# Opening of an eight-core transformer-block kernel: when the identity, the first transposes, the factor products and the first weight piece are placed

## The chip, the cores and the metric

The kernel runs on the 8 cores of one Trainium2 chip, the same program on every core, with two of the 16 sequences each and no exchange between cores. Cores 0 to 3 are one die, 4 to 7 the other. The time of an execution is the device time of its slowest core, in microseconds; lower is better. One execution was also recorded by the hardware profiler, which gives each core a span, from its first to its last instruction.

## The reference

A block of a network with a routed feed-forward layer, attention, and the same feed-forward layer again. Cut to what matters:

```python
# x: (16, 512, 128); E=8 experts, K=2 of them chosen for each token; H=16 heads of 64
def ffn(x):                                   # Wr (128,8), Wi (8,128,128), Wo (8,128,128)
    probs = softmax(xf @ Wr)
    topk_p, topk_i = top_k(probs, 2)
    hmix[t,k] = xf[t] @ Wi[topk_i[t,k]]
    o[t,k]    = hmix[t,k] @ Wo[topk_i[t,k]]
    return sum_k o[t,k] * topk_p[t,k]
x = x + 0.5 * ffn(layernorm(x))
x = x + attention(layernorm(x))               # causal, rotary on half of each head
x = x + 0.5 * ffn(layernorm(x))
```

## The kernel before

Each core holds its two sequences of 512 tokens as 2 x 4 tiles of 128 tokens (X). The two factors of an expert are multiplied once, M = Wi Wo (`products`), so that an expert is one 128x128 matrix; the eight of them stand side by side in two halves of 512 columns. For accuracy a product of two values is three matmuls: every operand is split into a high and a low part, the high part by a copy on ScalarE (`m_higher`, `high`, `higher`), the low part by a subtraction on VectorE (`m_lower`, `low`) or, for the attention's weights, on GpSimd (`lower_weights`).

Every engine has its own queue, written out by hand in program order, and semaphores join them. Each queue has a `prologue`, a loop over 2 sequences x 8 pairs of heads (`body`), and an `epilogue`. Only the prologue's work of the first feed-forward layer (here called the opening) concerns the change, about the first 27 us:

- SyncE and ScalarE issue the loads. SyncE: half of the first tokens, the first halves of both factors, then, once all first tokens have landed, the second halves, the rank table (used in choosing the experts), the attention's weights, the rotary tables and the rest. ScalarE: the other half of the first tokens, the identity for transposes, Wr.
- TensorE: padding matmuls on zeros (`keep_warm`), `products(0)`, the transposes of the four normalised tiles (`turn`), the router's `logits`, `products(1)`, then the experts: for each of 4 tiles and 2 halves three matmuls of 512 columns (`edge_experts`), first the lower half of all tiles, then the upper. Padding (`WARM_NORM`) bridges the time until the tokens are normalised for the attention, and their transposes follow.
- VectorE: statistics and normalising, the copy xT_full out of the transposes, M_lo(0), xT_lo, the ranking of the experts (`rank_experts`), `gates` with M_lo(1) in it, then `edge_mix`: the lower four experts of each tile are weighed by the gate and added into X, two tiles at a time; after that each tile's upper half is added and the next layer norm's statistics are taken (`tile_stats`).
- ScalarE: M_hi(0), xT_hi, the logits' copy, the exponential, M_hi(1), the high part of the attention's first weight piece, then `edge_gate`: the upper four experts of each tile, weighed, into Z. Then the other weight pieces.
- GpSimd: the inverse root of the layer norm, the low part of the first weight piece (`lower_weights(0)`, after a wait for the gates), then `edge_sum`: the sums of each tile's weighed upper experts. The inverse root for the attention's layer norm follows.

The order of tiles and halves that `edge_order` gives also sets the counts for which ScalarE and VectorE wait (`edge_count`). The same functions run once more at the kernel's end (edge 1), in the order tile by tile.

Of the kernel before, what the change touches and what calls it, by code (L numbers as in the profile page):

```python
# [23 lines left out]
QT = S // P  # L24
# [9 lines left out]
UNIT_BANKS = [0, 1, 2, 5, 6]  # L34


WARM_START = 16
WARM_FULL = 3
WARM_NORM = 31
WARM_PARTS = 6  # L40
WARM_QUERY = 4
WARM_SCORES = 7
WARM_PROBS = 1
WARM_FIRST = 3
WARM_LAST = 5
WARM_TAIL = 6

# [143 lines left out]
def build(nc, x, w_qkv, w_o, w_r, w_i, w_out, cos_q, sin_q, cos_k, sin_k, ident_d, rank_d, mask_d, out):  # L191
    outer = ExitStack()
    with outer:
# [15 lines left out]
        ident = sb("ident", [P, P])  # L209
        causal = sb("causal", [P, S])  # L210
        rank_table = sb("rank_table", [P, E + 1, E])
# [5 lines left out]
        with ExitStack() as st:  # L217
# [69 lines left out]
            EDGE_BANK = [0, 1, 2, 5, 6, 7, 3, 4]  # L287
# [42 lines left out]

            def edge_order(edge):

                return [(t, c) for c in range(2) for t in range(QT)] if edge == 0 else [(t, c) for t in range(QT) for c in range(2)]

            def edge_count(edge, t, c):
                return edge * QT * 2 + edge_order(edge).index((t, c)) + 1
# [35 lines left out]
            with nc.Block() as block:  # L372

                @block.tensor
                def _(pe):
# [14 lines left out]
                    def keep_warm(o, n):  # L390

                        for _ in range(n):
                            pe.matmul(o, zeros[:, 0:P], zeros[:, :], start=True, stop=True)  # L393
# [202 lines left out]
                    def prologue():  # L596

                        pe.wait_ge(padded, 1)
                        keep_warm(banks[:, SHARED_BANKS[0], :], WARM_START)
                        products(0)  # L600

                        pe.wait_ge(ident_in, 16)
                        turn("1", 0, 0)

                        pe.wait_ge(wr_in, 16)
                        logits("1", 0, 0, WARM_FULL)
                        products(1)
                        keep_warm(banks[:, EDGE_BANK[0], :], WARM_FIRST)
                        both_parts("1", 0, 0)

                        pe.wait_ge(m_low, 1)
                        edge_experts("1", 0, 0, (0,))

                        pe.wait_ge(m_low, 2)
                        edge_experts("1", 0, 0, (1,))

                        pe.wait_ge(edge_read_dve, 2)
                        keep_warm(banks[:, EDGE_BANK[0], :], WARM_NORM)
                        turn("", 0, 0)

                        project(0, 0, 0, ("K", "Q"), WARM_PARTS)
                        project(0, 0, 1, ("K",))
                        values(0, 0, 0)
                        keep_warm(banks[:, UNIT_BANKS[3], :], WARM_QUERY)
                        project(0, 0, 1, ("Q",))
                        keep_warm(banks[:, UNIT_BANKS[3], :], WARM_SCORES)

                        pe.wait_ge(wo_in, 16)
# [50 lines left out]
                def _(act):  # L679
# [108 lines left out]

                    def prologue():
                        act.dma_start(X[:, QT // 2:QT, :], tokens[:, QT // 2:QT, :]).then_inc(x_first_in, 16)  # L790
                        act.dma_start(ident[:, :], ident_d).then_inc(ident_in, 16)
                        act.dma_start(Wr[:, :], w_r).then_inc(wr_in, 16)
                        m_higher(0)
                        high("1", 0, 0)
                        copy_logits("1", 0, 0)
                        route_exp("1", 0, 0)
                        m_higher(1)

                        def higher(pieces):

                            for t, n in pieces:
                                piece = piece_of(t, n)
                                act.activation(piece(W_hi), piece(wn), ACT.Copy).then_inc(w_high, 1)

                        act.wait_ge(w_in, 16)
                        higher(W_PIECES[:1])
                        edge_gate("1", 0, 0)

                        act.wait_ge(wv_in, 16)
                        higher(W_PIECES[1:])  # L810
                        high("", 0, 0)
                        act.activation(rot[:, 0, 0, :], bank_of("Q", 0, 0, 0), ACT.Copy).then_inc(first_raw, 1)
                        values(0, 0, 0, True)
# [42 lines left out]
                def _(dve):  # L856
# [321 lines left out]
                    def prologue():  # L1178

                        dve.wait_ge(x_first_in, 32)  # L1180
                        norm_stats("1", 0, 0)
                        norm_apply("1", 0, 0)
                        low("1", 0, 0, lambda: m_lower(0))

                        dve.wait_ge(rank_in, 16)
                        rank_experts("1", 0, 0)
                        gates("1", 0, 0, lambda: m_lower(1))
                        edge_mix("1", 0, 0)
                        norm_stats("", 0, 0)
                        norm_apply("", 0, 0)  # L1190
                        low("", 0, 0)

                        dve.wait_ge(open_past, 1)

                        dve.wait_ge(mask_in, 16)

                        dve.wait_ge(tables_in, 64)
                        first_pair()
                        rotate(0, 0, 1, 2)

                        dve.wait_ge(x_in, 16)
# [45 lines left out]
                def _(pool):  # L1247
# [87 lines left out]
                    def prologue():  # L1335
                        pool.memset(minus_half[:, :], -0.5).then_inc(halved, 1)
                        pool.memset(zeros[:, :].bitcast(F32), 0.0).then_inc(padded, 1)  # L1337
                        pool.memset(causal[:, 0:S - P], 0.0).then_inc(open_past, 1)

                        pool.wait_ge(halved, 1)  # L1340
                        norm_rstd("1", 0, 0)

                        pool.wait_ge(gate_done, 1)
                        lower_weights(0)
                        edge_sum(0)
                        norm_rstd("", 0, 0)

                        pool.wait_ge(xn_done, norms("T", 0, 0) * QT)
                        lower_weights(1)

                        pool.wait_ge(tables_in, 64)

                        pool.wait_ge(first_raw, 1)
                        pool.tensor_tensor(rot[:, 0, 0, :], rot[:, 0, 0, :], tables[:, 0, :], ALU.mult).then_inc(first_cos, 1)
                        sum_rotated(0, 0, 1, 2)
# [35 lines left out]
                @block.sync  # L1391
                def _(sp):
                    sp.dma_start(X[:, 0:QT // 2, :], tokens[:, 0:QT // 2, :]).then_inc(x_first_in, 16)
                    sp.dma_start(wit[:, 0:HALF, :], w_i[:, 0:HALF, :]).then_inc(factors_in[0], 16)
                    sp.dma_start(woutn[:, 0:HALF, :], w_out[:, 0:HALF, :]).then_inc(factors_in[0], 16)

                    sp.wait_ge(x_first_in, 32)
                    sp.dma_start(wit[:, HALF:, :], w_i[:, HALF:, :]).then_inc(factors_in[1], 16)
                    sp.dma_start(woutn[:, HALF:, :], w_out[:, HALF:, :]).then_inc(factors_in[1], 16)
                    sp.dma_start(rank_table[:, :, :], rank_d).then_inc(rank_in, 16)  # L1400
                    w_parts = w_qkv.rearrange("d (t m) -> d t m", t=3)
                    sp.dma_start(wn[:, 0:2, :], w_parts[:, 0:2, :]).then_inc(w_in, 16)
                    for n, t in enumerate((cos_q, sin_q, cos_k, sin_k)):
                        sp.dma_start(tables[:, n, :], t).then_inc(tables_in, 16)
                    sp.dma_start(wn[:, 2, :], w_parts[:, 2, :]).then_inc(wv_in, 16)
                    sp.dma_start(causal[:, S - P:S], mask_d).then_inc(mask_in, 16)
                    sp.dma_start(WoT[:, :, :], w_o).then_inc(wo_in, 16)
                    sp.dma_start(X[:, QT:, :], tokens[:, QT:, :]).then_inc(x_in, 16)

                    o = out.rearrange("b (t p) d -> p b t d", p=P)  # L1410

                    def store(b, sh):


                        sp.wait_ge(summed, tiles("Y2", b, sh, QT - 1))
                        sp.dma_start(o[:, bass.ds(b + sh, 1), :, :], X[:, bass.ds((b + sh) * QT, QT), :].rearrange(
                            "p (a t) d -> p a t d", a=1)).then_inc(out_done, 16)

                    for b in range(B - 1):
                        store(b, 0)  # L1420
                    for t in range(0, QT, 2):

                        sp.wait_ge(edge_done, QT + t + 2)
                        sp.dma_start(o[:, B - 1, t:t + 2, :], X[:, (B - 1) * QT + t:(B - 1) * QT + t + 2, :]).then_inc(out_done, 16)

                    sp.wait_ge(out_done, 16 * (B - 1 + QT // 2))
# [48 lines left out]
```

## Time and profile before

| | before |
|---|---|
| time, median of 3 runs (lowest to highest) | 261.87 us (261.1 to 573.91) |
| time of the profiled execution | 259.5 us |
| its span, slowest core | 257.7 us |
| spans of the 8 cores | 255.6 to 257.7 us |
| TensorE matmul busy | 235.8 us, 92% of the span |
| VectorE busy | 184.9 us, 72% |
| ScalarE busy | 158.5 us, 62% |
| GpSimd busy | 125.7 us, 49% |
| chain that ended last, share of TensorE | 65% |
| the same, share of DMA | 3% |

The page's busy shares are averages over the whole span; nearly all of it is the loop over heads. The padding matmuls count as busy too. For the opening one reads the chain of waits in order of time, and the timelines of the engines in the first 28 us. In the rows, PE is TensorE (PEld its weight loads), DVE VectorE, ACT ScalarE, POOL GpSimd, SP SyncE; L with a number is a line of the kernel. The name probsT stands for the buffer that holds the factors in the opening, and "banks" for the accumulators.

### The profile page before, as it was taken

What the parts mean: (1) busy time and instruction counts of PE and PEld (TensorE: products, weight loads), DVE (VectorE), ACT (ScalarE), POOL (GpSimd) and SP (SyncE); (2) the same over time, 40 slices, a digit from 0 to 9 for tenths busy, and PEclk for the clock granted to TensorE, in tenths of its full rate; (3) what the DMA queues carried; (4) which work ended last, traced back from release to release, by engine and by line L of the source; (5) the groups of instructions that cost most, each with busy time, mean ns of one, the idle gap of its engine ahead of it and who ended that gap; (6) DMA issues with size and microseconds to landing.
All of it is one profiled execution on the core that took longest, in us unless ns stands there. A gap on an engine that the chain in (4) does not pass through costs nothing.

```text
span 257.7 us, 4465 instructions; the slowest of 8 cores (255.6 to 257.7 us)
## 1 busy us (share of the span) xinstructions
PE 235.8 (92%) x1418; PEld 157.9 (61%) x1418; DVE 184.9 (72%) x629; ACT 158.5 (62%) x488; POOL 125.7 (49%) x124
## 2 busy tenths in 40 slices
PE   7699996799999999989999999989999979999980
PEld 6488754467556757645765665555757646666760
DVE  3398589686996777976866469678486984753596
ACT  1248128468766464777668766876665758582733
POOL 2126448594669567837071609073452430404754
PEclk9999999999999999999999999999999999999997
DMA  5991000000000000000000000000000000000011
GB/s 81 304 325 53 0 0 1 0 3 1 0 4 0 0 3 1 1 3 0 3 0 0 1 3 1 0 3 0 0 4 0 0 3 1 0 4 0 0 41 41
DMA packets 4326, 5.69 MB, mean 22 GB/s; under 512 B 592, under 2 KB 2896, under 8 KB 4176
## 3 DMA queue, kind: packets, MB, share of 16 engines
q1 hardware_dynamic: 3744, 5.22, 7.1%
q8 instruction: 11, 0.18, 0.3%
q10 hardware_dynamic: 560, 0.20, 0.3%
q14 instruction: 11, 0.09, 0.1%
HBM read 4.89 MB, written 0.52 MB: 21 GB/s over the span
## 4 chain that ended last, share of the span: by engine, by line
PE 65%; DVE 17%; ACT 5%; POOL 4%; issue 4%; DMA 3%; SPq 0%; DVEq 0%; POOLq 0%; ACTq 0%
PE banks L498 14%; PE banks L532 11%; PE banks L512 11%; PE banks L393 5%; PE banks L565 5%; DVE probs L1097 4%; PE banks L386 3%; DMA probsT<-in_L_ffn_Wo_dram 3%; DVE rot L1057 3%; PE banks L474 3%; PE banks L387 3%; PE banks L388 3%; ACT probs L752 3%; PE banks L478 2%; PE banks L475 2%
## 5 line engine op out<-in xcount | busy, mean ns | idle before, releaser
L752 ACT ACTIVATE probs<-probs,negmax 128x512 f32<-128x512 f32 (+3 forms) x128 | 70.5, 554 | 27.4 <-DVE negmax L1097 27.4
L1097 DVE CUSTOM_DVE_ANT_0 probs<-banks,causal 128x512 f32<-128x512 f32 (+3 forms) x128 | 56.2, 485 | 34.9 <-PE banks L498 34.8
L1263 POOL TENSOR_TENSOR rot<-rot,tables 128x512 f32<-128x512 f32 x30 | 38.8, 1292 | 60.5 <-DVE rot L1057 59.3
L764 ACT ACTIVATE probsT<-banks 128x512 f32<-128x512 f32 (+3 forms) x128 | 47.4, 431 | 29.9 <-PE banks L512 29.8
L512 PEld LDWEIGHTS banks<-ident,probs 128*128 128x128 f32 x320 | 34.9, 141 | 29.4 <-issue 16.2
L498 PE MATMUL banks<-rot 64*128 64x512 f32 (+3 forms) x256 | 47.2, 467 | 4.6 <-ACT probsT L764 4.6
L512 PE MATMUL banks<-ident,probs 128*128 128x128 f32 x320 | 46.3, 280 | 0.0
L1267 POOL TENSOR_TENSOR rot<-rot 128x512 f32<-128x512 f32 x30 | 38.5, 1283 | 2.4
L532 PE MATMUL banks<-probsT,V 128*64 128x128 f32 (+3 forms) x256 | 38.2, 439 | 0.3 <-ACT probsT L764 0.2
L498 PEld LDWEIGHTS banks<-rot 64*128 64x128 f32 x256 | 20.8, 185 | 21.4 <-ACT probsT L764 8.8
L752 ACT ACTIVATION_READ_ACCUMULATOR probs<-probs,negmax 128x1 f32 x128 | 24.2, 189 | 0.0
L532 PEld LDWEIGHTS banks<-probsT,V 128*64 128x64 f32 x256 | 15.8, 136 | 13.6 <-issue 10.1
L393 PE MATMUL banks<-zeros 128*128 128x512 f32 x82 | 22.5, 421 | 1.3 <-POOL zeros L1337 1.3
L1281 POOL TENSOR_TENSOR Z<-Z 128x512 f32<-128x512 f32 x8 | 10.8, 1355 | 26.1 <-DVE Z L1013 25.9
L1057 DVE STREAM_SHUFFLE rot<-banks 128x512 f32<-128x512 f32 x30 | 22.1, 736 | 0.0
L1056 DVE TENSOR_TENSOR rot<-banks,tables 128x512 f32<-128x512 f32 x30 | 20.6, 687 | 1.1 <-PE banks L478 1.1
L393 PEld LDWEIGHTS banks<-zeros 128*128 128x128 f32 x82 | 16.2, 203 | 4.9 <-POOL zeros L1337 1.3
L565 PE MATMUL banks<-WoT,OT 128*128 128x128 f32 x128 | 15.7, 276 | 0.0
L565 PEld LDWEIGHTS banks<-WoT,OT 128*128 128x128 f32 x128 | 15.1, 192 | 1.0 <-issue 0.8
L474 PE MATMUL banks<-xT_hi,W_hi 128*128 128x512 f32 x32 | 15.2, 475 | 0.0
L386 PE MATMUL banks<-M_hi,xT_hi 128*128 128x512 f32 x32 | 13.7, 428 | 0.5 <-DVE xT_lo L932 0.5
L1332 POOL TENSOR_TENSOR W_lo<-wn,W_hi 128x512 fp32r<-128x512 f32 x6 | 7.7, 1289 | 11.3 <-DVE gate L997 9.6
(103 smaller groups left out, 338.5 us busy)
## 6 DMA issues: line engine op xcount, KB each, us to landing
wn<-in_L_attn_W_qkv_dram SPq DMA_DIRECT2D x1, 1024.0 KB, 8.5
probsT<-in_L_ffn_Wi_dram SPq DMA_DIRECT2D x2, 256.0 KB, 5.3
probsT<-in_L_ffn_Wo_dram SPq DMA_DIRECT2D x2, 256.0 KB, 6.6
wn<-in_L_attn_W_qkv_dram SPq DMA_DIRECT2D x1, 512.0 KB, 10.9
WoT<-in_L_attn_W_o_dram SPq DMA_DIRECT2D x1, 512.0 KB, 11.3
tables<-in_cos_q_dram SPq DMA_DIRECT2D x1, 256.0 KB, 8.3
tables<-in_sin_q_dram SPq DMA_DIRECT2D x1, 256.0 KB, 8.5
tables<-in_cos_k_dram SPq DMA_DIRECT2D x1, 256.0 KB, 8.7
```

What stands on the lines that cost most here:

```text
L393: pe.matmul(o, zeros[:, 0:P], zeros[:, :], start=True, stop=True)
L474: pe.matmul(o, W_hi[:, w, cols], xT_hi[""][:, :], start=True, stop=False)
L498: mm = pe.matmul(unit_bank(pair, u, a)[:, at:at + n], rot[OWN[a], r, 0, q], rot[OWN[a], r, 2, 0:n], start=(i == UNITS[u][0]), stop=(i == U ...
L512: mm = pe.transpose(unit_bank(pair, u, a)[:, to:to + P], probs[:, a, at:at + P], ident[:, :])
L532: mm = pe.matmul(banks[a * DK:(a + 1) * DK, O_BANK, j * P:S], V[:, j, hd * DK:(hd + 1) * DK], probsT[:, a, j, j * P:S], start=(j == QT - 1 ...
L565: mm = pe.matmul(o[:, i * P:(i + 1) * P], OT[:, p, i * P:(i + 1) * P], WoT[:, p, :], start=(p == pairs[0] and (i == 0 or last and i == QT ...
L752: ex = act.activation(probs[:, a, cols], probs[:, a, cols], ACT.Exp, scale=-1.0, bias=negmax[:, a, i:i + 1], accum_out=den[:, p % 2, i, a: ...
L764: cp = act.activation(probsT[:, a, 0:i + 1, i * P:(i + 1) * P], of.rearrange("p (j c) -> p j c", c=P), ACT.Copy)
L1057: dve.stream_shuffle(rot[:, r, n + 1, :], o, mask=swap).then_inc(shared_read_dve, 1)
L1097: mx = dve.tensor_tensor_reduce(probs[:, a, cols], unit_bank(pair, u, a)[:, at:at + (i + 1) * P], causal[:, S - (i + 1) * P:S], -1.0, 3e38 ...
L1263: pool.tensor_tensor(rot[:, r, n + 1, :], rot[:, r, n + 1, :], tables[:, n + 1, :], ALU.mult).then_inc(sin_done, 1)
L1267: pool.tensor_tensor(rot[:, r, n, :], rot[:, r, n, :], rot[:, r, n + 1, :], ALU.add).then_inc(qk_sum, 1)
```

## The change

SyncE loads the identity right behind its half of the first tokens, ahead of the factors, and no longer ScalarE; the rank table goes ahead of the second factor halves. TensorE transposes the first tiles and computes the logits ahead of both factor products, with 12 instead of 16 paddings in front; the experts go tile by tile, after both halves of M are split, with no padding ahead (it was 3) and 27 instead of 31 behind. ScalarE copies xT_hi and the logits before M_hi(0), and weighs the upper experts before it makes the high part of the first weight piece. VectorE makes M_lo(0) at the start of the gates and M_lo(1) behind them. GpSimd sums the upper experts first and makes the low part of the first weight piece after that.

```diff
-WARM_START = 16
+WARM_START = 12
-WARM_NORM = 31
+WARM_NORM = 27
-WARM_FIRST = 3
+WARM_FIRST = 0
...
             def edge_order(edge):
-                return [(t, c) for c in range(2) for t in range(QT)] if edge == 0 else [(t, c) for t in range(QT) for c in range(2)]
+                return [(t, c) for t in range(QT) for c in range(2)]
...
                         keep_warm(banks[:, SHARED_BANKS[0], :], WARM_START)
-                        products(0)
 
                         pe.wait_ge(ident_in, 16)
                         turn("1", 0, 0)
 
                         pe.wait_ge(wr_in, 16)
                         logits("1", 0, 0, WARM_FULL)
+                        products(0)
                         products(1)
+                        both_parts("1", 0, 0)
+
+                        pe.wait_ge(m_low, 2)
                         keep_warm(banks[:, EDGE_BANK[0], :], WARM_FIRST)
-                        both_parts("1", 0, 0)
-
-                        pe.wait_ge(m_low, 1)
-                        edge_experts("1", 0, 0, (0,))
-
-                        pe.wait_ge(m_low, 2)
-                        edge_experts("1", 0, 0, (1,))
+                        edge_experts("1", 0, 0)
...
                         act.dma_start(X[:, QT // 2:QT, :], tokens[:, QT // 2:QT, :]).then_inc(x_first_in, 16)
-                        act.dma_start(ident[:, :], ident_d).then_inc(ident_in, 16)
                         act.dma_start(Wr[:, :], w_r).then_inc(wr_in, 16)
-                        m_higher(0)
                         high("1", 0, 0)
                         copy_logits("1", 0, 0)
+                        m_higher(0)
                         route_exp("1", 0, 0)
                         m_higher(1)
...
+                        edge_gate("1", 0, 0)
+
                         act.wait_ge(w_in, 16)
                         higher(W_PIECES[:1])
-                        edge_gate("1", 0, 0)
...
                         norm_apply("1", 0, 0)
-                        low("1", 0, 0, lambda: m_lower(0))
+                        low("1", 0, 0)
 
                         dve.wait_ge(rank_in, 16)
                         rank_experts("1", 0, 0)
-                        gates("1", 0, 0, lambda: m_lower(1))
+                        gates("1", 0, 0, lambda: m_lower(0))
+                        m_lower(1)
                         edge_mix("1", 0, 0)
...
                         norm_rstd("1", 0, 0)
 
-                        pool.wait_ge(gate_done, 1)
+                        edge_sum(0)
                         lower_weights(0)
-                        edge_sum(0)
                         norm_rstd("", 0, 0)
...
                     sp.dma_start(X[:, 0:QT // 2, :], tokens[:, 0:QT // 2, :]).then_inc(x_first_in, 16)
+                    sp.dma_start(ident[:, :], ident_d).then_inc(ident_in, 16)
                     sp.dma_start(wit[:, 0:HALF, :], w_i[:, 0:HALF, :]).then_inc(factors_in[0], 16)
                     sp.dma_start(woutn[:, 0:HALF, :], w_out[:, 0:HALF, :]).then_inc(factors_in[0], 16)
 
                     sp.wait_ge(x_first_in, 32)
+                    sp.dma_start(rank_table[:, :, :], rank_d).then_inc(rank_in, 16)
                     sp.dma_start(wit[:, HALF:, :], w_i[:, HALF:, :]).then_inc(factors_in[1], 16)
                     sp.dma_start(woutn[:, HALF:, :], w_out[:, HALF:, :]).then_inc(factors_in[1], 16)
-                    sp.dma_start(rank_table[:, :, :], rank_d).then_inc(rank_in, 16)
```

## Rows read from the trace of the kernel before

**Rows 1.** Cores: span and mean granted TensorE clock, fastest and slowest core.
```profile
core 1: 255.6 us, clock 0.990
...
core 6: 257.7 us, clock 0.993
```

**Rows 2.** Chain that ended last, core 6: start us, us, what.
```profile
1.72 7.43 DMA probsT<-in_L_ffn_Wo_dram
...
9.20 1.16 PE banks L592 x8
```

**Rows 3.** Timeline of TensorE, cores 1 and 2: start us, us, instruction, [idle before].
```profile
7.07 1.16 PE L592 MATMUL banks<-probsT 128*128 128x128 f32 x8 [0.33 <-DMA probsT<-in_L_ffn_Wo_dram]
...
1.35 6.73 PE L393 MATMUL banks<-zeros 128*128 128x512 f32 x16 [1.35 <-POOL zeros L1337]
8.52 1.16 PE L592 MATMUL banks<-probsT 128*128 128x128 f32 x8 [0.43 <-DMA probsT<-in_L_ffn_Wo_dram]
```

**Rows 4.** Timeline of TensorE, core 6: paddings, first expert matmul, paddings behind.
```profile
1.34 5.62 PE L393 MATMUL banks<-zeros 128*128 128x512 f32 x16 [1.34 <-POOL zeros L1337]
...
13.93 0.19 PEld L386 LDWEIGHTS banks<-M_hi,xT_hi 128*128 128x128 f32 x1
...
14.16 0.39 PE L386 MATMUL banks<-M_hi,xT_hi 128*128 128x512 f32 x1
...
19.75 7.20 PE L393 MATMUL banks<-zeros 128*128 128x512 f32 x31
```

**Rows 5.** Timeline of ScalarE, core 6: the gates' tiles, and the second transposes' reader.
```profile
17.92 4.23 ACT L712 ACTIVATE Z<-banks,gate 128x128 f32<-128x128 f32 x16 [2.48 <-PE banks L388]
...
28.05 0.60 ACT L692 ACTIVATE xT_hi<-banks 128x512 fp32r<-128x512 f32 x1 [3.30 <-PE banks L406]
```

**Rows 6.** Timeline of VectorE, core 6, from the mixing of experts on.
```profile
16.66 4.23 DVE L1032 SCALAR_TENSOR_TENSOR X<-banks,gate,X 128x128 f32<-128x128 f32 x16
...
21.77 0.74 DVE L1047 TENSOR_TENSOR X<-X,Z 128x128 f32<-128x128 f32 x1 [0.50 <-POOL Z L1307]
...
23.30 0.29 DVE L1047 TENSOR_TENSOR X<-X,Z 128x128 f32<-128x128 f32 x1
...
24.46 0.29 DVE L867 BATCH_NORM_STATS2 stats<-X 128x6 f32<-128x128 f32 x1
...
26.52 1.12 DVE L918 TENSOR_SCALAR xn<-X,meanvar,rstd 128x128 f32<-128x128 f32 x4 [1.14 <-POOL rstd L1254]
```

**Rows 7.** Timeline of GpSimd, core 6: first weight piece, last two tiles' sums.
```profile
16.75 1.30 POOL L1332 TENSOR_TENSOR W_lo<-wn,W_hi 128x512 fp32r<-128x512 f32 x1 [9.64 <-DVE gate L997]
...
21.62 1.49 POOL L1302 TENSOR_TENSOR Z<-Z 128x256 f32<-128x256 f32 x2
```

**Rows 8.** Timeline of VectorE, core 6, up to the experts.
```profile
5.75 0.87 DVE L912 TENSOR_SCALAR xn<-X,meanvar 128x128 f32<-128x128 f32 x4
...
10.83 0.69 DVE L925 COPY xT_full<-banks 128x512 f32<-128x512 f32 x1 [4.21 <-PE banks L406]
...
12.97 0.19 DVE L940 TENSOR_REDUCE top<-logit 128x4 f32<-128x32 f32 x1
...
15.00 0.68 DVE L1175 TENSOR_TENSOR M_lo<-banks,M_hi 128x512 fp32r<-128x512 f32 x1
```

**Rows 9.** DMA, core 6: one issue by SP (start us, us); KB each, median us to landing.
```profile
4.71 0.44 SPq L1399 DMA_DIRECT2D probsT<-in_L_ffn_Wo_dram  x1
...
probsT<-in_L_ffn_Wi_dram SPq DMA_DIRECT2D x2, 256.0 KB, 5.3
probsT<-in_L_ffn_Wo_dram SPq DMA_DIRECT2D x2, 256.0 KB, 6.6
...
ident<-in_ident_dram ACTq DMA_DIRECT2D x1, 64.0 KB, 7.2
```

**Rows 10.** Busy us by engine (instructions) in a stretch, granted clock, DMA share, GB/s.
```profile
6.90:9.20 2.30, 0.07 (x2) 0.00 (x1) 0.00 (x0) 0.00 (x0) 0.21 (x1) 1.00 1.10 364
```

**Rows 11.** One line, core 6, whole span: duration ns min/median/max, first and last start.
```profile
L984 DVE TENSOR_TENSOR taken<-rank,rank_table x4: 191/192/1310, 15.9 to 248.3; 128x32 f32<-128x32 f32 x4
```

## The prediction before the change was run

> **What bounds the kernel now.** Read the spans of the cores first [rows 1], then the chain of waits of the slowest core, core 6 [rows 2]. The chain starts in a transfer: TensorE stands still until the first half of the second factor (w_out) has landed 7.43 us after its issue at 1.72, and only then, at 9.20, runs the eight factor products. The reader is to see that this one wait sets the kernel's end on every core. Core 1 starts the same products at 7.07, core 2 at 8.52 [rows 3]; span less that start is 255.6 - 7.07 = 248.5, 257.1 - 8.52 = 248.6 and for core 6 257.7 - 9.20 = 248.5 us. After the landing all cores do the same work in the same time, and the late landing makes the slow core.
>
> Two more stretches of the opening are set by something else. Call T the start of the first expert matmul, 14.16 on core 6 [rows 4]; the load ahead of it started 0.23 earlier. The 24 expert matmuls fill 14.16 to 19.75, 0.233 us each, and 31 padding matmuls (0.232 each) follow. Under that padding the real work is elsewhere: ScalarE weighs the upper half of the experts from 17.92 to 22.15, GpSimd sums until 23.11, VectorE adds until the last statistics end at 24.46 + 0.29 = 24.75, T + 10.6 [rows 5, 6, 7]. The normalised tokens follow from 26.52. Behind that nothing in the diff is left.
>
> **The change part by part: the front.** VectorE's normalised tiles start at 5.75 and end at 6.62 [rows 8], but the transposes stood behind the products, and xT_full came at 10.83. Now TensorE is free for them. In the second transposing, the last tile ended at 26.52 + 1.12 = 27.64 and the reader of the transposes started at 28.05 [rows 5, 6], 0.41 later; so xT_full starts at 6.62 + 0.41 = 7.03. From xT_full to the first reduction of the routing it is 12.97 - 10.83 = 2.14 us [rows 8] (with the logits and ScalarE's copies inside, both as before), so 9.17. That row also included the subtraction M_lo(0) between; it lay under ScalarE's copy, so taking it out saves nothing. From there to a subtraction of M it is 15.00 - 12.97 = 2.03, and from it to what follows the gates 16.66 - 15.00 = 1.66 [rows 6, 8]; with M_lo(0) in the place of M_lo(1) that is 9.17 + 3.69 = 12.86 for M_lo(1), which takes 0.68. Hop and first weight load add 0.06 + 0.23: T = 13.83.
>
> Each of its covers has to hold. M_hi(0) needs factors at 9.20, products 1.16, a copy 0.60 (of the shape of xT_hi's) [rows 2, 5] and a hop: 11.06, against 11.20 when VectorE comes to it. For M_hi(1) the second w_out half matters: two landings average 6.6 us [rows 9], the first took 7.43, so the second took 5.8 from 4.71: 10.5. The rank table now goes ahead of it, a seventh of a half's bytes; taken as 0.1 more. 10.6 + 1.16 + 0.60 + 0.1 = 12.46, against 12.86: covered by 0.4 us only. The rank table itself now follows the first factors, so it should land just behind 9.15, where the routing wants it at 9.17: zero to 0.2 later. M_lo(1), which needn't wait for the gate, may gain 0.1 back. I take T = 13.8, 0.36 earlier than before, though the products are no longer in the way: the routing chain on VectorE replaces them. The identity's DMA is one issue of some 0.45 us on SP's queue ahead of the factors (an issue there takes 0.44 [rows 9]) and one less on ScalarE's; the factor bytes ahead of 9.15 stay the same, so I cost it at nothing, 0.45 at worst for both factor landings, of which the covers swallow 0.15 and 0.4. Twelve for sixteen padding matmuls, and none for WARM_FIRST, cost nothing by themselves: TensorE waits there either way. Between the second products (end 11.8) and T it idles for 2 us; over an idle 2.3 us before, the granted clock stayed 1.00 [rows 10].
>
> **The change part by part: the tail.** Tile by tile, the upper half of tile t is done 1.4 (t + 1) us after T, and a reader starts 0.27 later (17.92 is 14.16 + 5 x 0.699 + 0.27). ScalarE needs 4.23 / 4 = 1.06 for a tile [rows 5], less than the 1.4 in which tiles now come: it starts its last tile at T + 5.86 and ends at T + 6.92, where before it ended at T + 8.0. GpSimd sums the last tile 0.16 later for 0.74 (half of 1.49 [rows 7]): until T + 7.82. VectorE mixes the second pair from T + 7 x 0.699 + 0.27 = T + 5.16, eight times 0.264, until T + 7.3; before, its sixteen ended at T + 6.7 [rows 6]. Then come its additions. Alone, six of the ten additions and statistics instructions took 23.30 to 24.75 [rows 6], 0.24 each: 2.4 us for ten, to T + 9.7. That would be 0.9 better than T + 10.6.
>
> But the third edit puts work beside them. W_lo's first piece, 1.30 us on GpSimd, ran at 16.75 [rows 7] beside VectorE's mixing, which did not slow: sixteen in 4.23, 0.264 each, throughout. Now ScalarE makes its input only after the last gate tile, at about T + 7.6, and GpSimd runs it right behind its last sum, T + 7.8 to T + 9.1, beside VectorE's additions, which read only SBUF. Such an addition takes 0.29 us alone but 0.74 beside GpSimd's sum, ending 0.15 behind that sum [rows 6, 7], and a routing instruction of 0.19 us took 1.31 beside a longer one [rows 11]. So one addition is held under the last sum (+0.4) and the next under W_lo's piece, ending at T + 9.25 instead of T + 8.2 (+1.05): statistics end at T + 11.15. In absolute time that is 13.8 + 11.15 = 24.95 against 24.75: +0.2. The bounds of the piece's price are nothing (it runs while VectorE works from PSUM, as before) and 1.30 (it holds for its whole length); I take 1.05, because the additions are the same form as those that the row shows held. The Trainium skill, page "SBUF — State Buffer", section "Who interferes with whom", says that a VectorE instruction with two SBUF inputs and a GpSimd instruction that reads SBUF exclude each other for a whole instruction; by that rule the sum is the one just made, while without it the tail would be the T + 9.7 above, and the rows agree with the rule.
>
> WARM_NORM's 27 end at T + 5.59 + 27 x 0.232 = T + 11.85, or 25.65, and the tokens come at 26.7 or later: the padding isn't the bound, so cutting it is free.
>
> **Sum.** -0.36 at T, +0.55 in the tail: +0.2 on the profiled execution, whose time is 259.5 (span 257.7), 0.9% under the median shown, 261.87. In core 6 the first factors landed 0.7 us later than on core 2, the next. Where no core lags so, T before is 13.48 and the end 24.07; after, the front hangs on tokens, routing and second factors, T = 13.7 without the late rank table, end 24.85: +0.8. I take +0.4, so 262.3 for the median of runs like those shown.
>
> **The rivals.** (B) The hold doesn't happen: W_lo's piece comes once the additions are done, later than T + 9.5, or slips between them. For it: GpSimd's place in time hangs on ScalarE's copy, which I placed to 0.2 us. Against it: nothing on GpSimd's queue stands between. Tail T + 9.7: 13.8 + 9.7 - 24.75 = -1.25, or -0.6 where no core lagged: 260.6 to 261.3.
> (C) The identity is late, ending slower. TensorE's transposes wait for it; needed at 6.62, and each later microsecond moves T by one. Before it took 7.2 us, landing at 8.5 for 64 KB [rows 9]; at that time again T moves by 1.9: +2.1 to 2.3, 264. Against it: it stands where the first factor half stood, 256 KB whose two landings average 5.3 us, which puts it before 6.6.
> (D) TensorE's clock comes up late, also slower. Core 6's sixteen padding matmuls took 5.62 us, a mix of 0.42 and 0.23; core 2's took 6.73, all at the slower level (1.2 of 2.4 GHz) [rows 3, 4]. Twelve slow ones end near 6.4, and behind them come transposes, three paddings, short logits and waits. It decides if a core is still slow then: the experts would start at 0.42 until the clock rises, some nine matmuls as on core 6, 9 x 0.19 = 1.7 us, at worst 24 x 0.19 = 4.5. That is +2.1, 264, at worst 266.8. Against it: transposes and paddings follow without a gap if the identity is there.
> That the front is not moved at all is excluded: it is the order of each queue.
>
> **Numbers.** The forecast 0.5 (262.1 to 262.8), B 0.25, C 0.1, D 0.15. The range reaches from B in a run like the lowest shown (261.1 - 1.2 = 259.9) to C and the usual D, 264.3. Faster or slower by 2% is 5.2 us, about what a measurement of this kernel can tell from no change; no case but D at its worst comes near it: 0.02 faster, 0.95 within, 0.03 slower.
>
> **What would show it.** xT_full near 7, the first expert matmul near 13.8 on every core, with the second factors or the routing as its releaser; ScalarE's gates paced by TensorE; additions of 0.7 to 1.3 us beside W_lo's first piece; statistics ending 11 us after T; core spans closer together than 255.6 to 257.7. I am wrong if the additions are all 0.29, if TensorE waits for the identity, or if the experts' matmuls stand 0.42 apart.

## The result, and the profile after

The changed kernel is slower: 263.22 us against 261.12 (medians of 8 executions each), a ratio of 1.0128 with a 95% interval of 1.0095 to 1.0162. A program on all eight cores has a second, slower state in some executions, such as the one of 573.91 us; ratios and counts of executions here leave those out, and the ratio is not the quotient of the two medians (1.008). The profiled execution's slowest core has a span of 261.4 us, where it was 257.7 [rows 1]. Read the cores first (span, and mean granted TensorE clock):

```profile
core 0: 259.3 us, clock 0.986
core 1: 257.5 us, clock 0.993
core 2: 257.5 us, clock 0.993
core 3: 259.5 us, clock 0.987
core 4: 259.6 us, clock 0.987
core 5: 260.2 us, clock 0.986
core 6: 261.4 us, clock 0.981
core 7: 260.8 us, clock 0.980
```

Two groups stand apart. Cores 1 and 2 have the clock of the kernel before; the other six have a lower one and are 1.8 to 3.9 us longer. In the 8 executions, 48 of 64 cores had a mean clock of 0.988 or less, with a median span of 260.1 us against 257.5 for the rest; in the 19 executions of the kernel before beside e1 to e4 (below) it was 11 of 152, and the median span of all cores was 256.4. So the cores with a steady clock became longer too, by about 1 us.

The second view is one of stretches: busy us of TensorE's matmuls (instructions), the same for its weight loads, VectorE, ScalarE and GpSimd, then the granted clock, DMA share and GB/s. The first four lines are core 6, the last three core 1:

```profile
9.00:12.40 3.40, 1.24 (x10) 1.05 (x10) 3.37 (x15) 0.96 (x3) 0.00 (x0) 1.00 0.96 231
12.40:15.40 3.00, 1.55 (x8) 1.26 (x7) 1.07 (x4) 0.60 (x1) 0.00 (x0) 0.50 0.89 287
15.46:19.20 3.74, 3.74 (x9) 2.96 (x10) 0.00 (x0) 0.74 (x3) 0.00 (x0) 0.50 1.01 332
19.30:22.80 3.50, 3.50 (x16) 2.82 (x16) 2.62 (x10) 2.59 (x10) 2.41 (x4) 1.00 0.55 194
...
8.40:11.40 3.00, 2.28 (x18) 1.90 (x17) 2.97 (x9) 0.97 (x3) 0.00 (x0) 1.00 0.99 295
11.40:13.20 1.80, 0.00 (x0) 0.03 (x1) 1.55 (x9) 0.60 (x1) 0.00 (x0) 1.00 0.87 286
13.30:18.80 5.50, 5.50 (x24) 4.46 (x25) 2.58 (x10) 3.42 (x12) 2.40 (x4) 1.00 0.99 318
```

On core 6 TensorE did the first products, then waited from about 9.95 to 12.11; the granted clock fell to 0.50 (1.2 of 2.4 GHz) at 12.39 and came back only at 19.2, after nine expert matmuls. On core 1 the wait between the products was shorter (0.7 us; the one behind them was 1.8) and the clock held; its 24 experts took 5.5 us. On cores 0 and 4 there was no wait between the products but one of 2.8 us behind them, and the clock fell there, at 13.3 and 13.7. The timeline of TensorE on core 6 shows what the fall costs:

```profile
8.81 1.14 PE L592 MATMUL banks<-probsT 128*128 128x128 f32 x8
12.11 1.85 PE L592 MATMUL banks<-probsT 128*128 128x128 f32 x8 [2.16 <-DMA probsT<-in_L_ffn_Wo_dram]
15.46 0.76 PE L386 MATMUL banks<-M_hi,xT_hi 128*128 128x512 f32 x1 [1.50 <-DVE M_lo L1172]
...
22.84 6.30 PE L393 MATMUL banks<-zeros 128*128 128x512 f32 x27
```

The second products take 1.85 us instead of 1.16 [rows 3], and the experts 22.84 - 15.46 = 7.38 us instead of 5.59 [rows 4]. The first expert matmul, at 14.16 before [rows 4], is at 15.46. Its releasers are in the chain that ended last (start us, us, what):

```profile
5.30 6.76 DMA probsT<-in_L_ffn_Wo_dram
...
12.11 1.86 PE banks L592 x8
13.97 0.02 issue
13.99 0.61 ACT M_hi L717
14.60 0.02 issue
14.62 0.70 DVE M_lo L1172
15.32 0.14 issue
15.46 0.76 PE banks L386
...
25.00 1.31 POOL W_lo L1330
```

The chain starts in a transfer again, now in the second half of w_out, which landed at 12.06 on core 6; the routing on VectorE no longer decides there. The tail of the opening is best read on core 1, where the clock held. VectorE:

```profile
5.43 0.87 DVE L909 TENSOR_SCALAR xn<-X,meanvar 128x128 f32<-128x128 f32 x4
6.72 0.69 DVE L922 COPY xT_full<-banks 128x512 f32<-128x512 f32 x1 [0.42 <-PE banks L406]
...
8.87 0.18 DVE L937 TENSOR_REDUCE top<-logit 128x4 f32<-128x32 f32 x1
...
12.37 0.68 DVE L1172 TENSOR_TENSOR M_lo<-banks,M_hi 128x512 fp32r<-128x512 f32 x1
...
18.38 2.16 DVE L1029 SCALAR_TENSOR_TENSOR X<-banks,gate,X 128x128 f32<-128x128 f32 x8 [0.55 <-PE banks L388]
20.46 2.05 DVE L1044 TENSOR_TENSOR X<-X,Z 128x128 f32<-128x128 f32 x2
...
24.11 0.29 DVE L864 BATCH_NORM_STATS2 stats<-X 128x6 f32<-128x128 f32 x1
```

and GpSimd beside it:

```profile
20.31 0.74 POOL L1300 TENSOR_TENSOR Z<-Z 128x256 f32<-128x256 f32 x1 [0.67 <-ACT Z L709]
21.01 1.35 POOL L1330 TENSOR_TENSOR W_lo<-wn,W_hi 128x512 fp32r<-128x512 f32 x1
```

Two additions that take 0.29 us each when alone [rows 6] take 2.05 together, and end 0.15 us behind the first weight piece (22.51 against 22.36). The statistics end at 24.40, 11.2 us after this core's first expert matmul at 13.20; before it was 10.6 on every core.

So core 6's loss of 3.6 us at the last statistics (28.34 against 24.75) is 1.3 in the start of the experts, 1.8 in their slower clock and, as read on core 1, 0.6 in the tail (the held additions less what the order by tiles saves; 3.7, with 0.1 taken up between). Its span is longer by 3.7.

### The profile page after: what moved, and what is told of

It is laid out like the page before. It is cut to its first block, busy times and chain, and to the rows that moved or that the text cites. A ratio compares the mean times of both kernels' runs of the same rounds, so it can differ in the third digit from the quotient of the medians.

```text
span 261.4 us, 4443 instructions; the slowest of 8 cores (257.5 to 261.4 us)
## 1 busy us (share of the span) xinstructions
PE 236.6 (91%) x1407; PEld 158.1 (60%) x1407; DVE 185.5 (71%) x629; ACT 159.0 (61%) x488; POOL 126.0 (48%) x124
## 4 chain that ended last, share of the span: by engine, by line
PE 58%; DVE 18%; ACT 8%; issue 6%; POOL 5%; DMA 4%; SPq 0%; DVEq 0%; POOLq 0%; ACTq 0%
PE banks L498 12%; PE banks L512 10%; PE banks L532 10%; PE banks L565 5%; DVE probs L1094 5%; PE banks L386 4%; ACT probs L749 3%; DVE rot L1054 3%; PE banks L387 3%; PE banks L388 3%; DMA probsT<-in_L_ffn_Wo_dram 3%; PE banks L474 2%; ACT probsT L761 2%; PE banks L393 2%; DVE rot L1053 2%
## 5 line engine op out<-in xcount | busy, mean ns | idle before, releaser
L532 PEld LDWEIGHTS banks<-probsT,V 128*64 128x64 f32 x256 | 15.9, 136 | 13.6 <-issue 10.1
L1279 POOL TENSOR_TENSOR Z<-Z 128x512 f32<-128x512 f32 x8 | 10.9, 1358 | 26.2 <-DVE Z L1010 25.9
L393 PE MATMUL banks<-zeros 128*128 128x512 f32 x71 | 20.0, 429 | 1.3 <-POOL zeros L1335 1.3
L393 PEld LDWEIGHTS banks<-zeros 128*128 128x128 f32 x71 | 14.5, 210 | 4.6 <-POOL zeros L1335 1.3
L386 PE MATMUL banks<-M_hi,xT_hi 128*128 128x512 f32 x32 | 14.5, 454 | 1.9 <-DVE M_lo L1172 1.5
L387 PE MATMUL banks<-M_lo,xT_hi 128*128 128x512 f32 x32 | 13.3, 417 | 0.0
## 6 DMA issues: line engine op xcount, KB each, us to landing
probsT<-in_L_ffn_Wi_dram SPq DMA_DIRECT2D x2, 256.0 KB, 4.9
probsT<-in_L_ffn_Wo_dram SPq DMA_DIRECT2D x2, 256.0 KB, 6.6
wn<-in_L_attn_W_qkv_dram SPq DMA_DIRECT2D x1, 512.0 KB, 10.7
WoT<-in_L_attn_W_o_dram SPq DMA_DIRECT2D x1, 512.0 KB, 10.7
tables<-in_cos_q_dram SPq DMA_DIRECT2D x1, 256.0 KB, 9.2
tables<-in_sin_q_dram SPq DMA_DIRECT2D x1, 256.0 KB, 9.8
tables<-in_cos_k_dram SPq DMA_DIRECT2D x1, 256.0 KB, 9.8
```

The costliest lines, as they stand in the source:

```text
L532: mm = pe.matmul(banks[a * DK:(a + 1) * DK, O_BANK, j * P:S], V[:, j, hd * DK:(hd + 1) * DK], probsT[:, a, j, j * P:S], start=(j == QT - 1 ...
```

## The experiments

Three theories: C, the granted clock falls in the opening and slows products and experts; L, the second factors land later than before; P, the first weight piece holds VectorE's additions. Each run has one profiled execution; it gives, over the 8 cores and in us, the landing of the second factors, the first expert matmul (T), the time from T to the end of the last statistics, and the cores whose granted clock went to 0.50 before 20 us:

| kernel | ratio to before (95%) | second factors, mean (last) | T | T to statistics | cores with a fall |
|---|---|---|---|---|---|
| before | 1 | 10.2 (10.8) | 12.0 to 14.2 | 10.6 | 0 |
| changed | 1.0128 (1.0095 to 1.0162) | 10.8 (12.1) | 13.2 to 15.5 | 11.2, with a fall 12.5 to 12.9 | 6 |
| e1 padding behind | 1.0102 (1.0065 to 1.0139) | 11.0 (11.9) | 13.3 to 15.8 | 11.1 to 11.3 | 3 |
| e2 padding at both | 1.0062 (1.0039 to 1.0084) | 10.6 (11.7) | 13.0 to 14.4 | 11.2 | 0 |
| e3 piece back | 1.0103 (1.0064 to 1.0143) | 10.8 (11.9) | 13.5 to 14.6 | 10.1, with a fall 11.4 to 12.8 | 7 |
| e4 both padded, piece back | 1.0041 (1.0010 to 1.0072) | 11.1 (12.6) | 12.6 to 15.3 | 10.1 | 0 |
| e5 rank table behind | 1.0178 (1.0131 to 1.0224) | 10.3 (11.0) | 14.0 to 15.6 | 11.2, with a fall 12.6 to 13.9 | 7 |
| e6 e4, rank table by ScalarE | 1.0018 (0.9980 to 1.0056) | 10.5 (11.3) | 13.6 to 14.1 | 10.1 | 0 |
| e7 e6, no wait for tokens | 1.0001 (0.9964 to 1.0039) | 10.7 (11.7) | 13.5 to 14.8 | 10.1 | 0 |
| e8 before, new loads alone | 0.9997 (0.9966 to 1.0028) | 10.9 (11.9) | 12.5 to 13.6 | 10.6 | 0 |
| e9 e6, halves in the old order | 0.9986 (0.9953 to 1.0019) | 10.8 (11.9) | 12.2 to 14.2 | 10.6 to 10.7 | 1 |
| e10 e9 without padding | 1.0012 (0.9978 to 1.0047) | 10.4 (11.3) | 11.9 to 13.1 | 10.6 to 10.7, with a fall 11.3 to 11.8 | 2 |

**e1, padding behind the second products.**

```diff
                         products(0)
                         products(1)
+                        keep_warm(banks[:, EDGE_BANK[0], :], 6)
                         both_parts("1", 0, 0)
```

> The changed kernel with six padding matmuls on zeros (1.4 us) put behind the second factor products, where TensorE otherwise waits for M_lo; nothing else. Theory C (the granted clock falls to 1.2 GHz in the light stretch between the logits and the experts, and the first experts then run at 0.43 us instead of 0.233): the cores whose second factors land early (such as 0, 3 and 4 of the changed kernel's profile) keep a clock of 0.993 and lose their 2 us; cores that wait long between the two products may still fall. Ratio to before 1.004 to 1.010, where the changed kernel has 1.0128. Theory L (the second factor halves land late, 11.4 to 12.1 on three cores): no gain, 1.013. Theory P (the additions are held by the first weight piece): no gain, statistics end 11.1 us after the first expert matmul as before.

The result lies between: three cores with a fall instead of six, and a mean clock of 0.988 or less on 10 of 40 cores in its five executions (48 of 64 in the changed kernel). The ratio of 1.0102 alone can't be told from the changed kernel's. The three cores with a fall are the ones whose second factors landed last (11.5 to 11.9 us; the other five by 11.1). TensorE on one of them, core 5:

```profile
8.61 1.14 PE L592 MATMUL banks<-probsT 128*128 128x128 f32 x8
11.93 1.35 PE L592 MATMUL banks<-probsT 128*128 128x128 f32 x8 [2.18 <-DMA probsT<-in_L_ffn_Wo_dram]
12.93 2.91 PE L393 MATMUL banks<-zeros 128*128 128x512 f32 x6
15.64 0.63 PE L386 MATMUL banks<-M_hi,xT_hi 128*128 128x512 f32 x1
```

Its clock fell at 12.76, behind a wait of 2.2 us between short matmuls, before the padding could begin; the six paddings themselves then ran slowly, 2.91 us instead of 1.64. So the wait behind the products was one place, and the wait between them another.

**e2, padding at both places.**

```diff
                         products(0)
+                        keep_warm(banks[:, EDGE_BANK[0], :], 4)
                         products(1)
+                        keep_warm(banks[:, EDGE_BANK[0], :], 6)
                         both_parts("1", 0, 0)
```

> The changed kernel with four paddings between the first and the second factor products and six behind the second. Theory C: no core's clock falls in the opening, every core near 0.993; all expert matmuls 0.233 apart; spans 257 to 259 us; ratio 1.002 to 1.007, what is left being the late second factors and the held additions. Theory L: 1.013 or slightly more, since four paddings (0.93 us) can delay the second products of cores whose factors are early. If e1 already gives all of it, the stretch behind the second products is the one that matters; if only e2 does, the wait between the products too.

No core's clock fell in the opening, and half the loss is gone: 1.0062. Over its ten executions, 8 of 80 cores had a mean clock of 0.988 or less, about the share of the kernel before. Core 4, whose second factors landed at 11.11:

```profile
9.44 1.18 PE L393 MATMUL banks<-zeros 128*128 128x512 f32 x4
11.16 1.16 PE L592 MATMUL banks<-probsT 128*128 128x128 f32 x8 [0.54 <-DMA probsT<-in_L_ffn_Wo_dram]
12.07 1.64 PE L393 MATMUL banks<-zeros 128*128 128x512 f32 x6
13.82 0.47 PE L386 MATMUL banks<-M_hi,xT_hi 128*128 128x512 f32 x1
```

The paddings compute nothing that is used, so this is C shown with the work unchanged. It also shows that the twelve paddings at the start, four fewer than before, aren't to blame: e2 has the same twelve.

**e3, the first weight piece back in its old place.**

```diff
+                        act.wait_ge(w_in, 16)
+                        higher(W_PIECES[:1])
                         edge_gate("1", 0, 0)
-
-                        act.wait_ge(w_in, 16)
-                        higher(W_PIECES[:1])
...
+                        pool.wait_ge(gate_done, 1)
+                        lower_weights(0)
                         edge_sum(0)
-                        lower_weights(0)
```

> The changed kernel with the first weight piece back in its old place: ScalarE makes its high part ahead of the gates, GpSimd its low part ahead of the upper experts' sums. Theory P: the additions after the last sum take 0.29 us each instead of up to 1.4, the statistics end 9.9 to 10.1 us after the first expert matmul instead of 11.1 (12.9 on core 6 with its slow experts instead of the 12.9 there less 1.2); ratio 1.007 to 1.009, clocks as low as in the changed kernel. Theories C and L alone: no gain, 1.013.

The ratio of 1.0103 came out above the 1.007 to 1.009 expected, with seven cores' clocks fallen; from four executions, its interval covers the expected range and the changed kernel's 1.0128 alike, so the time doesn't decide here. The tail does, and it is as expected. On core 6, the one with a steady clock, GpSimd makes the piece early and VectorE's first two additions take 0.93 us, held only by the last sum:

```profile
15.33 1.30 POOL L1329 TENSOR_TENSOR W_lo<-wn,W_hi 128x512 fp32r<-128x512 f32 x1 [8.61 <-ACT W_hi L799]
```

```profile
20.74 0.93 DVE L1043 TENSOR_TENSOR X<-X,Z 128x128 f32<-128x128 f32 x2
...
23.27 0.29 DVE L863 BATCH_NORM_STATS2 stats<-X 128x6 f32<-128x128 f32 x1
```

T to statistics is 10.1 instead of 11.2: the piece costs 1.1 us. P is shown. With the piece back, the order by tiles ends 0.5 us earlier after T than the kernel before (10.6).

**e4, both.**

> e2 and e3 together: paddings at both places and the first weight piece in its old place. If C and P are separate, the gains add: ratio 0.997 to 1.003, clock 0.993 on all cores, statistics 9.9 to 10.1 us after the first expert matmul; if the tail is bound elsewhere once the clock stays up, no better than the better of e2 and e3. What then remains against before is the front: the first expert matmul at 13.3 to 14.8 by the second factors' landing.

10.1 us after T on every core and no fall in the opening: the two effects are separate. The ratio can't be told from that of e2, but the median span of all cores, over ten executions each, went from 258.2 us in e2 to 257.2, about the 1.1 us of the piece. The ratio of 1.0041 lies a little above what was expected; what remains is T, 12.6 to 15.3, with the second factors at 11.1 on average and 12.6 at the latest.

**e5, the rank table behind the second factors.** The table's one load moves behind the two loads of the second halves; nothing else.

> The changed kernel with the rank table's load back behind the second factor halves; the identity stays where the change put it. Theory O (the loads' new order makes the second factors late: they landed at 9.3 to 12.6 us, mean 10.9, in five profiles with the new order, at 9.4 to 10.75, mean 10.2, in the profile before): their mean over the cores comes back to about 10.2. Theory R (it is the spread of one execution to the next): the mean stays near 10.9. In both the rank table lands near 10.5 and the routing begins there instead of at 9.2, so the first expert matmul of a core moves to about 15; clocks fall as in the changed kernel; ratio 1.013 to 1.022.

The second factors' mean came back to 10.3, as theory O says, by which the order of the loads on the queue sets it; in the six profiles with the table ahead of them on the queue (changed, e1 to e4, e8) it was 10.6 to 11.1, in the two with it behind 10.2 and 10.3. Identity and first factors stood in the new order here too, so this points to the table. It does not show it: these are single profiles, and in the four with the table on ScalarE's queue (e6, e7, e9, e10) the mean was 10.4 to 10.8, so that theory R, the spread from one execution to the next, stays possible. The routing then waits for the table, T is 14.0 to 15.6, TensorE waits longer, and the ratio of the two executions is the highest of all, with an interval that overlaps the changed kernel's.

**e6, the rank table issued by ScalarE; e7, besides that no wait for the tokens.**

```diff
                         act.dma_start(Wr[:, :], w_r).then_inc(wr_in, 16)
+                        act.dma_start(rank_table[:, :, :], rank_d).then_inc(rank_in, 16)
...
-                    sp.wait_ge(x_first_in, 32)
-                    sp.dma_start(rank_table[:, :, :], rank_d).then_inc(rank_in, 16)
                     sp.dma_start(wit[:, HALF:, :], w_i[:, HALF:, :]).then_inc(factors_in[1], 16)
```

(e6 keeps the wait for the tokens.)

> The kernel of e4 (paddings at both places, first weight piece back) with the rank table issued by ScalarE behind Wr, so neither ahead of nor behind the second factors. Theory O: second factors back to a mean of 10.2 to 10.4, the first expert matmul at 13.3 to 13.9 on all cores, ratio 0.999 to 1.003, where e4 has 1.0041. Theory R: second factors' mean 10.9, ratio as e4.

> The kernel of e6 without SyncE's wait for the first tokens ahead of the second factor halves, so these queue up right behind the first halves. If the second factors' landing is what is left of the loss: landing near 9.5 to 10, the first expert matmul set by the routing alone at 13.2 to 13.7 on every core, core spans 255.5 to 256.5, ratio 0.996 to 1.000, at or under before. If the transfers are bound by bytes and not by their issue, landing near 10.2 and the ratio of e6. The tokens could come later by sharing the queues: each microsecond there moves all behind it by one.

In e6 the second factors landed at a mean of 10.5, between the 10.2 to 10.4 of O and the 10.9 of R, and T was 13.6 to 14.1 on all cores; the ratio, 1.0018, can't be told from 1. In e7 the second half of w_out was issued at 3.1 us on average instead of 4.6 and did not land earlier (mean 10.7), and the first factors came later (mean 8.9 instead of 8.4): an earlier issue alone gains nothing, which fits transfers bound by their bytes. Its ratio can't be told from that of e6.

**e8, the loads alone.** The kernel before with only the two load moves.

> The kernel before with the new order of loads alone: identity behind the first tokens on SyncE's queue, rank table ahead of the second factor halves; every engine's work in its old order. Theory O: second factors' mean 10.9, still hidden since the second products start at 10.4 to 12.5 there; first factors 0 to 0.5 later, and with them the whole kernel: ratio 1.000 to 1.003. Theory R: second factors 10.2, ratio 0.998 to 1.002. The clock stays up in the opening in both.

Second factors at a mean of 10.9, as O says (and R doesn't), and no effect on the time that the ratio could show, 0.9997: in the old order of work TensorE waited for them on two cores only, 0.6 us on core 0 and 0.4 on core 6. The identity landed at 4.6 instead of 6.8 on average, and that gains nothing there either. The load order costs clearly only together with the new order of work.

**e9, the experts' halves in the old order; e10, without padding.** e9 is e6 with

```diff
-                return [(t, c) for t in range(QT) for c in range(2)]
+                return [(t, c) for c in range(2) for t in range(QT)] if edge == 0 else [(t, c) for t in range(QT) for c in range(2)]
...
                         products(1)
-                        keep_warm(banks[:, EDGE_BANK[0], :], 6)
                         both_parts("1", 0, 0)
-                        pe.wait_ge(m_low, 2)
-                        keep_warm(banks[:, EDGE_BANK[0], :], WARM_FIRST)
-                        edge_experts("1", 0, 0)
+                        pe.wait_ge(m_low, 1)
+                        edge_experts("1", 0, 0, (0,))
+                        pe.wait_ge(m_low, 2)
+                        edge_experts("1", 0, 0, (1,))
```

> The kernel of e6 with the experts in the old order, lower halves of all tiles first, each half waiting only for its own half of M, and no padding behind the second products (the four between the products stay). If what is left of the loss is that the first expert matmul hangs on the end of the routing (M_lo(1) behind the gates, 13.6 to 14.1 us in e6), it now starts behind the second products at 11.9 to 12.8 us, VectorE's and ScalarE's weighing follows the gates without waiting for TensorE, and the statistics end 10.1 to 10.6 us after it: core spans 255 to 256.5 us, ratio 0.990 to 0.997, faster than before and than the change. If the tile order itself is what shortens the tail, the statistics end later than 10.6 us after the first expert matmul and the ratio is 1.000 or above.

> The kernel of e9 without the four paddings between the products, so that TensorE waits 0.5 to 2 us there and goes straight from the second products to the experts. Theory C in its wide form (any wait of some 2 us between short matmuls lets the clock fall): cores with late second factors show a granted clock of 0.50 for a stretch before 16 us, as three cores of e1 did, and spans 1.5 to 2 us longer. In its narrow form (the two waits together are needed): every core keeps 1.00 in the opening and the ratio is that of e9 or 0.001 to 0.002 below, the paddings no longer delaying early second factors.

e9 starts the experts at 12.2 to 12.6 on seven cores, ends the statistics 10.6 to 10.7 us later, and its cores have a median span of 256.0 us over all executions, 0.5 under before's 256.5 (the median over cores of 19 executions on the same chip). Its ratio of 0.9986 does not clear no change: it is the lowest of these, but not shown to beat the kernel before, and the gain of up to 1% that was expected isn't there. Core 6 also had a fall, at 9.8 us, in a third place: TensorE had waited 0.88 us between the logits and the first products.

```profile
9.87 2.08 PE L592 MATMUL banks<-probsT 128*128 128x128 f32 x8 [0.88 <-DMA probsT<-in_L_ffn_Wo_dram]
```

In e10 the wait between the products alone lets the clock fall on two cores of eight. Core 1, in stretches:

```profile
9.10:11.20 2.10, 0.83 (x8) 0.64 (x6) 2.07 (x8) 0.85 (x3) 0.00 (x0) 1.00 0.98 246
11.30:14.50 3.20, 3.15 (x11) 2.87 (x12) 1.87 (x10) 0.60 (x1) 0.00 (x0) 0.50 0.98 282
```

So the wait between the products is enough for a fall (theory C in its wide form), and over ten executions each, 22 of 80 cores had a mean clock of 0.988 or less, against 5 of 80 in e9. The length of one wait doesn't decide it: core 5 fell with a wait of 0.76 us between the products, core 7 held with 1.09. The ratio of e10, 1.0012, can't be told from that of e9.

## Why the prediction was wrong

The forecast was no change (+0.4 us of 262), and the kernel became 1.3% slower. Taken by its steps:

- **The front.** xT_full was predicted at 7.03 and the routing's first reduction at 9.17 on core 6; they came at 7.15 and 9.29. The identity landed at 4.6 on core 6, so rival C of the prediction (identity late) is out. On the four cores where the routing decides (0, 1, 3 and 4), T was 13.2 to 13.9, around the predicted 13.7 to 13.8. A small miss: on cores 0, 3 and 4 the twelve paddings ran until 6.7 to 6.8 and held the transposes, so they did not "cost nothing by themselves" there. Core 6, then core 4, where xT_full waited 1.25 us for the transposes instead of 0.42:

```profile
7.15 0.69 DVE L922 COPY xT_full<-banks 128x512 f32<-128x512 f32 x1 [0.42 <-PE banks L406]
...
9.29 0.19 DVE L937 TENSOR_REDUCE top<-logit 128x4 f32<-128x32 f32 x1
...
7.39 0.69 DVE L922 COPY xT_full<-banks 128x512 f32<-128x512 f32 x1 [1.25 <-PE banks L406]
```

- **The step that failed first** is the cover of the second products: "The rank table now goes ahead of it, a seventh of a half's bytes; taken as 0.1 more." The second factors became 0.6 us later on average, and on cores 5 to 7 they landed at 11.4 to 12.1 instead of the 10.6 predicted, so the cover of 0.4 us was gone there: T 14.6 to 15.5. The term counted the table's bytes and not its issue, though the identity's issue was counted. On core 6 after the change, on SyncE's queue:

```profile
4.45 0.33 SPq L1396 DMA_DIRECT2D rank_table<-in_rank_dram  x1
...
5.30 0.43 SPq L1398 DMA_DIRECT2D probsT<-in_L_ffn_Wo_dram  x1
```

Over the cores, the second half of w_out is issued at 4.99 on average instead of 4.37 and takes 5.8 us to land in both kernels, so the later issue is as large as the later landing. That the table's place is the cause is likely from e5 but not shown, and e7 speaks against the issue alone.
- **The step that failed with the larger price** is "over an idle 2.3 us before, the granted clock stayed 1.00 [rows 10]", read as if any wait of two microseconds were free. That wait stood behind sixteen long paddings. In the changed kernel, the waits stand between and behind short matmuls (logits, products), and on six cores of eight the clock fell. The prediction's own sign of being wrong came true: on core 6 the experts' matmuls stand 0.43 us apart until 19.2. Rival D had the price right, "nine matmuls [...] 9 x 0.19 = 1.7 us", against 1.8 measured on core 6, which has nine slow matmuls too, but put it at the wrong moment: the clock came up in time at the start and fell later, so its argument against itself ("transposes and paddings follow without a gap") was beside the point. e2, where padding alone brings the clock back, shows it. At the end of the statistics the falls cost 1.3 to 1.7 us, T to statistics of 12.5 to 12.9 against 11.2. D had a chance of 0.15; the removed paddings were taken to "cost nothing by themselves", and the waits of the new order were not priced at all.
- **The tail** was right: T + 11.15 predicted, 11.2 measured, and 10.1 with the piece back, where the prediction's T + 9.7 left out the 0.4 that it put on the last sum itself. The Trainium skill's page "SBUF — State Buffer", section "Who interferes with whom", says that a VectorE instruction with two SBUF inputs contends with a GpSimd instruction that reads SBUF. The trace agrees: two additions take 2.05 us beside GpSimd's last sum and its piece, and 0.93 beside the sum alone. Rival B is out.
- **WARM_NORM**: the padding ended before the tokens came on every core, as said; 27 was no bound.
- **The sum over cores.** It was worked for the slowest core as if one cause set it. Over the eight cores T was 13.0 on average before; the routing put it at 13.2 at the earliest, so the new front was no gain on most cores even without a late transfer. And the metric is the slowest of eight, so a fall that can hit each core almost surely hits one: in each of the 8 executions at least five cores had a mean clock of 0.988 or less. That turned a rival of chance 0.15 into the rule.

## What to carry to other kernels

A padding matmul that looks free may be what holds the clock: before taking one away, or putting short matmuls and waits in its place, look at what TensorE does in the whole stretch and not at the length of a single wait. When work is moved off the critical path, see which engine's idle time it lands beside: the weight piece was harmless beside VectorE's mixing from PSUM and cost 1.1 us beside its additions from SBUF. And a cover of 0.4 us on a transfer is no cover, since the landings spread over cores by 2 us and the slowest core counts.

## What was not expected of the hardware

With the 36 KB rank table ahead of them, the 512 KB of second factors landed about 0.6 us later in the mean over cores, where the table's bytes at the rate in the stretches above (some 300 GB/s) would give 0.12 by an estimate; which part the table's issue, the tokens' landing or the spread of single executions has in it stays open. The granted clock also falls on single cores in the middle of the kernel, away from the opening: to 0.50 at 212.9 us on core 2 of e2 and at 75.7 on core 5 of e4. The five such falls in these profiles (the others in e3, e9 and e10) all stand at 74.6 to 75.7 or at 212.3 to 212.9, behind a lighter stretch of the loop: TensorE was busy for 3.8 us of 70.0 to 75.7 on core 5 of e4, and for 3.9 of 207.0 to 212.8 on core 2 of e2. In the kernel before, 17 of 152 cores had a mean clock of 0.988 or less in the 19 executions beside e9, with a median span of 258.2 us against 256.4 for the others, and 12 of the 19 executions had such a core. The slowest core's time therefore seems to carry such a fall in more than half of the executions, which may be part of why a gain of 0.5 us per core, as in e9, can't be seen in the ratio. Why it falls there on so few cores stays open.
